# A decoder layer on one core: the first batch's projections read a centred x, and 10 products of zeros instead of 16 stand in front

## Chip, core and metric

The kernel runs on one core of one Trainium2 chip. The metric is the device time of one execution in microseconds (us), lower is better. Five engines with queues of their own work side by side and meet at semaphores: TensorE (PE, with its weight loads as PEld), VectorE (DVE), ScalarE (ACT), GpSimd (POOL) and SyncE (SP), which here issues the transfers.

## What is computed

The input x has 4 batches of 256 rows of 256 numbers. The layer adds three parts to it, each fed by a layer norm without weights. The change touches only the first part, and of it only batch 0.

```python
def _layernorm(x, axis=-1, eps=1e-05):
    m = jnp.mean(x, axis=axis, keepdims=True)
    v = jnp.var(x, axis=axis, keepdims=True)
    return (x - m) / jnp.sqrt(v + eps)
...
x = x + attn(_layernorm(x), Wqkv, Wo)       # 16 heads of 16, rotary angles on q and k, causal softmax
x = x + xattn(_layernorm(x), ctx, mask)     # softmax(x ctx^T / 16, masked) ctx
x = x + ffn(_layernorm(x), gate, w1, w2, w3, sw1, sw2, sw3)   # 8 experts, top 2, and a shared one
...
qkv = x @ Wqkv                              # in attn
q, k = _rope(q, cos, sin), _rope(k, cos, sin)   # products with cos and sin, then sums
```

## The kernel before, in words

A batch is two tiles of 128 rows (`t` = 0, 1). The work is cut into steps such as `qk.0` or `v.0`, and the table `ORDER` lists for each engine the order in which it takes its steps; each engine follows its list strictly, and semaphores hold a step until its inputs are there. Nothing else decides the order.

The steps that the change and the prediction touch stand at the very start:

- **Products of zeros.** As soon as POOL has written the tile `still` (L356), PE multiplies it with itself 16 times (`idle_products`, L904), 512 columns each. The results are never read. The steps `early.3` and `early.1` are three and one more of them.
- **Layer norm of batch 0.** DVE takes mean and variance of `res` (`ln1.0`: L591, L594, result `mv`). POOL makes from them `rstd` = (variance + eps)^-0.5 and `shift` = -mean x `rstd` (`ln_rstd`, L369 to L372). ACT writes the normalised x into `xn1`, one instruction for each tile (`ln1n.0`, L447).
- **Transposes.** PE turns `xn1` by four transposes into `bank0` (`xt.0`, L790), ACT copies that into `xt_s` (L435), and PE multiplies it by the weights: `qk.0` and `qk.1` for the q and k of the two tiles, `v.0` for v (all L796). Each f32 product is shown as two matmuls in the trace.
- **Rotary angles.** DVE multiplies the bank of `qk.n` by cosines (L646) and sines (L649, two instructions), POOL adds the two (`rot`, L391), ACT copies the sum (`sh.n`, L500, L501) and POOL takes remainders (L398, L401) into `stk`. PE then transposes `stk` (`tr.0` onwards, L947), and scores, softmax and values follow. DVE's `zero.0` (L623) is a fill of 1.76 us between its `qk.0` and `qk.1`.
- **v in three parts.** ACT writes the upper part of v from its bank as bf16 (`v.0`, L486); DVE subtracts it in the bank (L628); the middle and the low part follow in the steps `vm.0` (L490, L634).

The orders of the four engines up to there are these; DVE's `ln1.1` and ACT's `ln1n.1` belong to the layer norm of batch 1:

```text
PE:   (16 products of zeros) xt.0 early.3 qk.0 qk.1 early.1 v.0 xt.1 tr.0 tr.1 qk.2 tr.2 tr.3 m.0
DVE:  ln1.0 ln1.1 qk.0 zero.0 qk.1 v.0 ln1.2 kt.2 kt.3 qk.2 m.0
ACT:  ln1n.0 xt.0 ln1n.1 sh.0 v.0 xt.1 tr.0 tr.1 sh.1 vm.0
POOL: ln1.0 ln1.1 qk.0 sh.0 qk.1 ln1.2 sh.1
```

Of the kernel before, what the change touches and what calls it, by code (L numbers as in the profile page):

```python
# [5 lines left out]
ALU = mybir.AluOpType  # L6
ACT = mybir.ActivationFunctionType
# [7 lines left out]
P = 128  # L15
B, S, C = 4, 256, 256
NT = S // P
KC = C // P
H, DH = 16, 16
# [42 lines left out]
        w3.5 w3.6 w3.7 w3.8 ln2.3 w3.9 w3.10 w3.11 w3.12 w12.13 ln3.3 w3.13  # L62
    """,
    "ACT": """
        ln1n.0 xt.0 ln1n.1 sh.0 v.0 xt.1 tr.0 tr.1 sh.1 vm.0 w12.0 w12.1 tr.4 tr.5 sh.2 ln1n.2 sh.3 v.1 w12.2 w12.3
        mt.0 xt.2 w12.4 mt.1 vm.1 tr.8 tr.9 s.0 s.1 tr.12 tr.13 s.2 s.3 h.0 s.4 s.5 h.1 sh.4 s.6 w12.5 s.7 s.8 h.2 s.9
        s.10 s.11 h.3 mt.2 w12.6 tr.16 tr.17 s.12 s.13 sh.5 s.14 h.4 s.15 ot.0 v.2 tr.20 tr.21 s.16 s.17 ln1n.3 vm.2
        h.5 ln2n.0 s.18 s.19 t2.0 xt.3 s.20 h.6 xs.0 pt.0 sh.6 s.21 s.22 s.23 h.7 ln3n.0 mt.3 t3.0 tr.24 tr.25 sh.7
# [39 lines left out]
def decoder_layer(nc, x, ctx, ctx_t, mask, wqkv, wo, w1, w2, w3, cos, sin, out):  # L108
    with ExitStack() as es:
# [20 lines left out]
        res = sb("res", [P, B * NT, C])  # L130
# [3 lines left out]
        cos_t = sb("cos_t", [P, NT, DH // 2])  # L134
        sin_t = sb("sin_t", [P, NT, 2, DH // 2])
# [7 lines left out]
        pw = sb("pw", [P, 2])  # L143
# [83 lines left out]
        def x1_bank(b):  # L227

            return ps_out if b == 1 else ps_x1
# [117 lines left out]
        @block.gpsimd  # L347
        def _(eng):
            chain = [0]

            def link(ins):
                chain[0] += 1
                ins.then_inc(s["pool_chain"], 1)
                eng.wait_ge(s["pool_chain"], chain[0])

            eng.memset(still[:], 0.0).then_inc(s["still_ok"], 1)  # L356
            eng.memset(pw[:], -0.5)
            eng.memset(ident_b[:], 0.0)
            eng.memset(causal_b[:], 0.0)
            eng.memset(earlier[:], 1.0)  # L360
            link(eng.memset(ident[:], 0.0))
            eng.affine_select(out=ident[:], in_=ident[:], compare_op=ALU.not_equal, fill=1.0, base=0,
                              pattern=[[-1, P]], channel_multiplier=1).then_inc(s["const"], 1)

            def ln_rstd(n, b):
                eng.wait_ge(s[f"ln_mv{n}"], b + 1)
                if b >= 2:
                    eng.wait_ge(s[f"ln_xn{n}"], b - 1)
                link(eng.tensor_scalar(vare[:, b % 2, n, :], mv[:, b % 2, n, :, 1], EPS, None, ALU.add))  # L369
                link(eng.tensor_tensor(rstd[:, b % 2, n, :], vare[:, b % 2, n, :], pw[:], ALU.pow))  # L370
                link(eng.tensor_tensor(shift[:, b % 2, n, :], mv[:, b % 2, n, :, 0], rstd[:, b % 2, n, :], ALU.mult))
                eng.tensor_scalar(shift[:, b % 2, n, :], shift[:, b % 2, n, :], -1.0, None, ALU.mult).then_inc(s[f"ln_rstd{n}"], 1)  # L372

            for part, b in steps("POOL"):
                if part == "ln1":
                    ln_rstd(0, b)
                    if b == 0:
                        eng.affine_select(out=ident_b[:], in_=ident_b[:], compare_op=ALU.not_equal, fill=1.0, base=0,
                                          pattern=[[-1, P]], channel_multiplier=1)
                        eng.affine_select(out=earlier[:], in_=earlier[:], compare_op=ALU.is_gt, fill=0.0, base=0,  # L380
                                          pattern=[[1, E], [-1, E]], channel_multiplier=0)
                        eng.affine_select(out=causal_b[:], in_=causal_b[:], compare_op=ALU.is_ge, fill=NEG, base=0,
                                          pattern=[[-1, P]], channel_multiplier=1).then_inc(s["const"], 1)
                elif part == "qk":

                    n = b
                    eng.wait_ge(s["rope_ok"], n + 1)
                    if n >= 2:
                        eng.wait_ge(s["stk_hi"], 2 * (n - 1))
                        eng.wait_ge(s["stk_lo"], n - 1)  # L390
                    eng.tensor_tensor(rot[:, n % 2].rearrange("p g (a i) -> p a g i", a=2), rope_c[:], rope_s[:],  # L391
                                      ALU.add)\
                        .then_inc(s["rot_ok"], 1)
                elif part == "sh":

                    n = b
                    eng.wait_ge(s["stk_hi"], 2 * n + 1)
                    eng.tensor_tensor(stk[:, n % 2, 0:H, DH:2 * DH], rot[:, n % 2, 0:H, :], stk[:, n % 2, 0:H, 0:DH].bitcast(F32),  # L398
                                      ALU.subtract)
                    eng.wait_ge(s["stk_hi"], 2 * n + 2)  # L400
                    eng.tensor_tensor(stk[:, n % 2, H:2 * H, 2 * DH:3 * DH], rot[:, n % 2, H:2 * H, :],  # L401
                                      stk[:, n % 2, H:2 * H, 0:DH].bitcast(F32), ALU.subtract).then_inc(s["stk_lo"], 1)
                elif part == "tr" and b == 7:
                    eng.wait_ge(s["mask_in"], 16)
                    eng.tensor_scalar(mask_add[:], mask_u8[:], -1.0, -NEG, ALU.add, ALU.mult).then_inc(s["mask_ok"], 1)
                elif part == "h":

                    eng.wait_ge(s["p_hi"], b + 1)
                    eng.tensor_tensor(prob_lo[:, b % 2], prob[:, b % 2], prob_hi[:, b % 2], ALU.subtract)\  # L409
                        .then_inc(s["p_lo"], 1)  # L410
                elif part == "w12":

                    raw, hi, lo = up_weights(b)
                    w = "w1" if b < UPW else "w2"
                    eng.wait_ge(s[w + "_hi_ok"], b % UPW + 1)
                    eng.tensor_tensor(lo, raw, hi.bitcast(F32), ALU.subtract).then_inc(s[w + "_ok"], 1)
                elif part == "w3":
                    j = b
                    eng.wait_ge(s["w3_hi_ok"], b + 1)
                    eng.tensor_tensor(w3_lo[:, j], w3_raw[:, j], w3_hi[:, j].bitcast(F32), ALU.subtract)\  # L420
                        .then_inc(s["w3_ok"], 1)
                elif part == "ln2":
                    ln_rstd(1, b)
                elif part == "ln3":
                    ln_rstd(2, b)
# [3 lines left out]
        def _(act):  # L429
# [27 lines left out]
            for part, b in steps("ACT"):  # L457
# [23 lines left out]
                elif part == "v":  # L481

                    act.wait_ge(s["v_ps"], b + 1)
                    if b >= 2:
                        act.wait_ge(s["o_ps"], NG * (b - 1))
                    act.copy(v_st[:, b % 2, :, :, 0, 0:DH], x1_bank(b)[:].rearrange("p (t h d) -> p t h d", t=NT, d=DH))\  # L486
                        .then_inc(s["v_hi"], 1)
                elif part == "vm":
                    act.wait_ge(s["v_mid"], 2 * b + 1)
                    act.copy(v_st[:, b % 2, :, :, 1, 0:DH], x1_bank(b)[:].rearrange("p (t h d) -> p t h d", t=NT, d=DH))\  # L490
# [88 lines left out]
        def _(dve):  # L579
# [7 lines left out]
            def moments(b, n):  # L587
                if b >= 2:
                    dve.wait_ge(s[f"ln_rstd{n}"], b - 1)
                for t in range(NT):  # L590
                    ins = dve.bn_stats(stats[:, b % 2, n, t, :], res[:, NT * b + t, :])  # L591
                link(ins)
                for t in range(NT):
                    ins = dve.bn_aggr(mv[:, b % 2, n, t, :], stats[:, b % 2, n, t, :])  # L594
                ins.then_inc(s[f"ln_mv{n}"], 1)
# [21 lines left out]
            for part, b in steps("DVE"):  # L617
                if part == "ln1":
                    dve.wait_ge(s[f"x_in{b}"], 16)
                    moments(b, 0)  # L620
                elif part == "zero":

                    dve.memset(q_t[SLOT * b:SLOT * (b + 1), 1, :, 1 - b, :].bitcast(F32), 0.0)\  # L623
                        .then_inc(s["zero1_ok"], 1)
                elif part == "v":

                    dve.wait_ge(s["v_hi"], 2 * b + 1)
                    dve.tensor_tensor(x1_bank(b)[:].rearrange("p (t h d) -> p t h d", t=NT, d=DH),  # L628
                                      x1_bank(b)[:].rearrange("p (t h d) -> p t h d", t=NT, d=DH),
                                      v_st[:, b % 2, :, :, 0, 0:DH], ALU.subtract).then_inc(s["v_mid"], 1)  # L630
                elif part == "vm":

                    dve.wait_ge(s["v_hi"], 2 * b + 2)
# [3 lines left out]
                elif part == "qk":  # L637
# [5 lines left out]
                    if n:  # L643
                        dve.wait_ge(s["rot_ok"], n)
                    qk = qk_bank(n)[:].rearrange("p (a g i) -> p a g i", a=2, i=DH // 2)
                    dve.tensor_tensor(rope_c[:].rearrange("p a g i -> p (a g) i"), qk.rearrange("p a g i -> p (a g) i"),  # L646
                                      cos_t[:, t, None, :].broadcast_to([P, 4 * H, DH // 2]), ALU.mult)
                    for a in range(2):
                        ins = dve.tensor_tensor(rope_s[:, a], qk[:, 1 - a],  # L649
                                                sin_t[:, t, a, None, :].broadcast_to([P, 2 * H, DH // 2]), ALU.mult)  # L650
                    ins.then_inc(s["rope_ok"], 1)
                elif part == "m":
                    if b and b % FILLS == 0:
# [124 lines left out]
        def _(pe):  # L778
# [122 lines left out]
            def idle_products(bk, n):  # L901

                for _ in range(n):
                    pe.matmul(bk[:], still[:, 0:P], still[:], start=True, stop=True)  # L904

            out_tiles = [ps_tail[:, t * C:(t + 1) * C] for t in range(NT)]
            pe.wait_ge(s["still_ok"], 1)
            idle_products(ps_tail, 16)
            pe.wait_ge(s["const"], 1)
            for part, b in steps("PE"):  # L910
                if part == "xt":
# [167 lines left out]
```

## Time and profile before

| | |
|---|---|
| median of 3 runs | 268.79 us (268.69 to 268.83) |
| the profiled execution, its own time | 269.07 us |
| span of the core in it | 267.3 us |
| TensorE matmul (PE) busy | 256.1 us, 96% |
| ScalarE (ACT) busy | 171.5 us, 64% |
| VectorE (DVE) busy | 163.0 us, 61% |
| GpSimd (POOL) busy | 121.2 us, 45% |

The span is the part of the execution between the first and the last recorded work; what lies around it is 269.07 - 267.3 = 1.8 us. Busy shares are averages over stages with different limits, and the ends of pipelined matmuls are modelled. The chain of work that ended last tells for each moment which engine the end of the kernel hangs on; in it a piece lasts until the next one takes over.

### The profile page before, as it was taken

How to read it: one execution, taken by the hardware profiler on the slowest of the kernel's cores; microseconds unless marked ns; L12 is line 12 of the kernel's file. 1: busy time of each engine (PE TensorE's matmuls, PEld its weight loads, DVE VectorE, ACT ScalarE, POOL GpSimd, SP SyncE). 2: the span in 40 equal slices, each digit the busy share in tenths (PEclk: the TensorE clock that was granted, in tenths of full speed). 3: DMA queues.
4: the chain of work that ended last, by engine and by line, in shares of the span. 5: the costliest groups of instructions: out<-in, count | busy, mean ns of one | idle time of the engine just before them, and what ended most of it. 6: DMA issues, size and time to landing. Idle time of an engine off the chain costs nothing.

```text
span 267.3 us, 4780 instructions
## 1 busy us (share of the span) xinstructions
PE 256.1 (96%) x1766; PEld 204.0 (76%) x1766; DVE 163.0 (61%) x337; ACT 171.5 (64%) x288; POOL 121.2 (45%) x131
## 2 busy tenths in 40 slices
PE   7989989989999999999999999989999999999994
PEld 2457757868867878767788888878888887989884
DVE  3479975866868656766462765554644664654653
ACT  7389588989976999999988363268334452232220
POOL 4473754997868839696669066342120000000000
PEclk9999999999999999999999999999999999999999
DMA  7892000000002008000308700000000008700002
GB/s 250 308 405 83 1 2 2 1 6 0 2 0 78 5 0 276 5 4 0 83 2 239 193 0 1 2 0 4 0 0 0 2 32 266 216 0 0 2 1 78
DMA packets 11574, 17.07 MB, mean 64 GB/s; under 512 B 1616, under 2 KB 7952, under 8 KB 11552
## 3 DMA queue, kind: packets, MB, share of 16 engines
q1 hardware_dynamic: 11552, 16.77, 19.7%
q8 instruction: 14, 0.23, 0.3%
q14 instruction: 8, 0.07, 0.1%
HBM read 15.62 MB, written 1.08 MB: 62 GB/s over the span
## 4 chain that ended last, share of the span: by engine, by line
PE 76%; ACT 8%; issue 6%; DVE 5%; DMA 3%; POOL 2%; DVEq 0%; ACTq 0%; POOLq 0%
PE bank L783 25%; PE bank L894 12%; PE bank L796 11%; PE bank L947 4%; PE bank L837 4%; PE bank L790 3%; PE bank L861 3%; PE bank L904 3%; PE bank L823 2%; PE bank L816 2%; PE bank L841 2%; ACT q_t L511 2%; DMA comb_b<-comb_dram 1%; ACT q_t L510 1%; PE bank L818 1%
## 5 line engine op out<-in xcount | busy, mean ns | idle before, releaser
L409 POOL TENSOR_TENSOR prob_lo<-prob,prob_hi 128x1536 f16<-128x1536 f32 x16 | 50.3, 3147 | 8.7 <-ACT prob_hi L532 8.7
L783 PE MATMUL bank<-x_hi,w_hi 128*128 128x512 f32 x112 | 45.4, 406 | 0.3 <-DVE h_c L751 0.2
L783 PE MATMUL bank<-x_hi,w_lo 128*128 128x512 f32 x112 | 44.2, 395 | 0.0
L783 PE MATMUL bank<-x_lo,w_hi 128*128 128x512 f32 x112 | 44.1, 393 | 0.0
L765 DVE TENSOR_TENSOR h_lo<-h_c,h_hi 128x512 fp32r<-128x512 f32 x28 | 20.9, 751 | 27.2 <-ACT h_hi L575 27.2
L609 DVE TENSOR_REDUCE negm<-bank 128x2 f32<-128x512 f32 (+1 forms) x48 | 31.5, 684 | 5.1 <-PE bank L818 3.0
L894 PE MATMUL bank<-w_hi,h_hi 128*128 128x256 f32 x112 | 32.7, 292 | 0.5 <-DVE h_lo L765 0.5
L569 ACT ACTIVATE h_s<-bank 128x512 f32<-128x512 f32 x28 | 16.5, 595 | 24.8 <-PE bank L783 24.8
L575 ACT CAST h_hi<-h_c 128x512 fp32r<-128x512 f32 x28 | 17.2, 618 | 23.0 <-PE bank L894 14.1
L894 PE MATMUL bank<-w_lo,h_hi 128*128 128x256 f32 x112 | 31.7, 283 | 0.0
L894 PE MATMUL bank<-w_hi,h_lo 128*128 128x256 f32 x112 | 31.7, 283 | 0.0
L525 ACT ACTIVATE prob<-bank 128x512 f32<-128x512 f32 x48 | 27.2, 594 | 2.3 <-PE bank L841 2.0
L751 DVE TENSOR_TENSOR h_c<-bank,h_s 128x512 f32<-128x512 f32 x28 | 19.2, 687 | 14.3 <-ACT h_s L569 11.4
L783 PEld LDWEIGHTS bank<-x_hi,w_hi 128*128 128x128 f32 x112 | 21.1, 188 | 5.6 <-issue 0.9
L783 PEld LDWEIGHTS bank<-x_hi,w_lo 128*128 128x128 f32 x112 | 21.0, 188 | 5.0
L783 PEld LDWEIGHTS bank<-x_lo,w_hi 128*128 128x128 f32 x112 | 21.1, 188 | 4.0
L532 ACT CAST prob_hi<-prob 128x1536 f16<-128x1536 f32 x16 | 23.6, 1474 | 0.3
L837 PE MATMUL bank<-q_t,k_t 113*128 113x512 f32 (+1 forms) x64 | 22.7, 412 | 0.2 <-DMA q_t<-negm_t 0.2
L894 PEld LDWEIGHTS bank<-w_hi,h_hi 128*128 128x128 f32 x112 | 21.4, 191 | 1.7 <-DVE h_lo L765 1.1
L796 PE MATMUL bank<-wqkv_s,xt_s 128*128 128x512 f32 (+1 forms) x64 | 22.6, 488 | 0.0
L894 PEld LDWEIGHTS bank<-w_lo,h_hi 128*128 128x128 f32 x112 | 21.4, 191 | 0.5
L894 PEld LDWEIGHTS bank<-w_hi,h_lo 128*128 128x128 f32 x112 | 21.4, 191 | 0.0
(123 smaller groups left out, 538.7 us busy)
## 6 DMA issues: line engine op xcount, KB each, us to landing
w_raw<-w SPq DMA_DIRECT2D x3, 1792.0 KB, 8.6
comb_b<-comb_dram SPq DMA_DIRECT2D x8, 256.0 KB, 5.2
res<-x SPq DMA_DIRECT2D x4, 256.0 KB, 7.0
ctxt_s<-ctx_t SPq DMA_DIRECT2D x4, 256.0 KB, 6.5
ctx_s<-ctx SPq DMA_DIRECT2D x4, 256.0 KB, 6.6
out<-res SPq DMA_DIRECT2D x8, 128.0 KB, 3.1
comb_b<-comb_dram SPq DMA_DIRECT2D x4, 224.0 KB, 4.7
wqkv_s<-wqkv SPq DMA_DIRECT2D x1, 768.0 KB, 4.4
```

Source lines behind the costliest of these rows:

```text
L409: eng.tensor_tensor(prob_lo[:, b % 2], prob[:, b % 2], prob_hi[:, b % 2], ALU.subtract)\
L525: act.activation(prob[:, g % 2, i, :], ps_s[b % 2][:], ACT.Exp, scale=DH ** -0.5)\
L532: act.copy(prob_hi[:, b % 2], prob[:, b % 2]).then_inc(s["p_hi"], 1)
L569: act.activation(h_s[:, m % 2], h1_bank[h_pair(m)][:], ACT.Silu).then_inc(s["hs_ok"], 1)
L575: act.copy(h_hi[:, m % 2], h_c[:, m % 2]).then_inc(s["hhi_ok"], 1)
L609: dve.tensor_reduce(maxes, bk[:].rearrange("p (r k) -> p r k", r=maxes.shape[-1]), AX.X, ALU.max, negate=True).then_inc(s["sm_max"], 1)
L751: ins = dve.tensor_tensor(h_c[:, m % 2], h2_bank[h_pair(m)][:], h_s[:, m % 2], ALU.mult)
L765: dve.tensor_tensor(h_lo[:, m % 2], h_c[:, m % 2], h_hi[:, m % 2].bitcast(F32), ALU.subtract)\
L783: ins = pe.matmul(dst, a(k), c(k), start=(k == 0 and i == 0), stop=(k == kt - 1 and i == 2))
L796: ins = pe.matmul(dst, lhs(k), rhs(k), start=(k == 0), stop=(k == KC - 1))
L837: pe.matmul(ps_s[n % 2][:, c * w:(c + 1) * w], k_t[0:SHIFT + 1, b % 2, j, k0:k0 + P], q_t[0:SHIFT + 1, b % 2, j, :, k0:S], start=(c == 0), ...
L894: ins = pe.matmul(y_tile(t), a[:, m % 2, tok], c[:, j, :], start=(j == 0 and i == 0 and t % 2 == 0), stop=(j == FT - 1 and i == 2), skip_g ...
```

## The change

For batch 0 alone, x is no longer normalised ahead of the projections. DVE subtracts the mean from `res` itself, by two instructions behind `ln1.0`, and the transposes and projections run on this centred x. The factor `rstd` of each row is multiplied in where DVE and ACT read the banks: in the products with cosines and sines (`qk.0`, `qk.1`), in the bf16 copy of v (now two instructions instead of one) and in the subtraction behind it (two instead of one). POOL's `ln_rstd` for batch 0 ends with `rstd`, ACT's step `ln1n.0` is gone, and the row of products of zeros has 10 instead of 16. For batch 2, whose `rstd` goes into the same place, POOL waits until the readers of batch 0 are done.

```diff
     "ACT": """
-        ln1n.0 xt.0 ln1n.1 sh.0 v.0 xt.1 tr.0 tr.1 sh.1 vm.0 w12.0 w12.1 tr.4 tr.5 sh.2 ln1n.2 sh.3 v.1 w12.2 w12.3
+        xt.0 ln1n.1 sh.0 v.0 xt.1 tr.0 tr.1 sh.1 vm.0 w12.0 w12.1 tr.4 tr.5 sh.2 ln1n.2 sh.3 v.1 w12.2 w12.3
...
+                if n == 0 and b == 2:
+                    eng.wait_ge(s["rope_ok"], 2)
+                    eng.wait_ge(s["v_mid"], 1)
                 link(eng.tensor_scalar(vare[:, b % 2, n, :], mv[:, b % 2, n, :, 1], EPS, None, ALU.add))
-                link(eng.tensor_tensor(rstd[:, b % 2, n, :], vare[:, b % 2, n, :], pw[:], ALU.pow))
+                ins = eng.tensor_tensor(rstd[:, b % 2, n, :], vare[:, b % 2, n, :], pw[:], ALU.pow)
+                if n == 0 and b == 0:
+                    ins.then_inc(s["ln_rstd0"], 1)
+                    return
+                link(ins)
...
+                        act.wait_ge(s["ln_rstd0"], 1)
+                        for t in range(NT):
+                            ins = act.activation(v_st[:, 0, t, :, 0, 0:DH], parts[:, t], ACT.Identity,
+                                                 scale=rstd[:, 0, 0, t:t + 1])
+                        ins.then_inc(s["v_hi"], 1)
...
                     moments(b, 0)
+                    if b == 0:
+
+                        dve.wait_ge(s["ln_mv0"], 1)
+                        for t in range(NT):
+                            ins = dve.tensor_scalar(xn1[:, t, :], res[:, t, :], mv[:, 0, 0, t, 0:1], None, ALU.subtract)
+                        ins.then_inc(s["ln_xn0"], 1)
...
+                        for t in range(NT):
+                            ins = dve.scalar_tensor_tensor(out=parts[:, t], in0=parts[:, t], scalar=rstd[:, 0, 0, t:t + 1],
+                                                           in1=v_st[:, 0, t, :, 0, 0:DH], op0=ALU.mult, op1=ALU.subtract)
+                        ins.then_inc(s["v_mid"], 1)
...
+                    if n < NT:
+
+                        dve.wait_ge(s["ln_rstd0"], 1)
+                        r = rstd[:, 0, 0, t:t + 1]
+                        dve.scalar_tensor_tensor(out=rope_c[:].rearrange("p a g i -> p (a g) i"),
+                                                 in0=qk.rearrange("p a g i -> p (a g) i"), scalar=r, in1=cos_b,
+                                                 op0=ALU.mult, op1=ALU.mult)
+                        for a in range(2):
+                            ins = dve.scalar_tensor_tensor(out=rope_s[:, a], in0=qk[:, 1 - a], scalar=r, in1=sin_b[a],
+                                                           op0=ALU.mult, op1=ALU.mult)
...
             pe.wait_ge(s["still_ok"], 1)
-            idle_products(ps_tail, 16)
+            idle_products(ps_tail, 10)
```

The instruction rows of VectorE from the moments of batch 0 to those of batch 2, before (`res` is x, `mv` mean and variance, `bank` a bank of PSUM):

```order
L591 BN_STATS stats<-res 128x6 x2
L594 BN_AGGR mv<-stats 128x2 x2
...
L646 TENSOR_TENSOR rope_c<-bank,cos_t 128x512
L649 TENSOR_TENSOR rope_s<-bank,sin_t 128x256 x2
L623 MEMSET q_t 64x8x256
...
L628 TENSOR_TENSOR bank<-bank,v_st 128x512
```

The same stretch of VectorE in the changed kernel:

```order
L606 BN_STATS stats<-res 128x6 x2
L609 BN_AGGR mv<-stats 128x2 x2
L640 TENSOR_SCALAR xn<-res,mv 128x256 x2
...
L679 SCALAR_TENSOR_TENSOR rope_c<-bank,rstd,cos_t 128x512
L683 SCALAR_TENSOR_TENSOR rope_s<-bank,rstd,sin_t 128x256 x2
L644 MEMSET q_t 64x8x256
...
L655 SCALAR_TENSOR_TENSOR bank<-bank,rstd,v_st 128x256 x2
```

Two subtractions have come in behind the moments of batch 0, ahead of those of batch 1; the products of `qk.0` and `qk.1` have a second multiplication, and the one subtraction of v has become two.

ScalarE from its start to the second part of q, before:

```order
L454 CAST q_t<-still 64x8x256 x2
L447 ACTIVATE xn<-res,shift,rstd 128x256 x2
L435 COPY xt_s<-bank 128x512
...
L500 CAST stk<-rot 128x32x16
L501 CAST stk<-rot 128x16x32
L486 CAST v_st<-bank 128x32x16
```

The same stretch of ScalarE in the changed kernel:

```order
L461 CAST q_t<-still 64x8x256 x2
L442 COPY xt_s<-bank 128x512
L454 ACTIVATE xn<-res,shift,rstd 128x256 x2
L515 CAST stk<-rot 128x32x16
L516 CAST stk<-rot 128x16x32
L500 ACTIVATE v_st<-bank,rstd 128x16x16 x2
```

The first pair of normalisations is gone, so that the copy of the transposes is the first thing behind the fills; the pair that is left is that of batch 1. The cast of v has become two activations.

## Rows read from the trace of the kernel before

**Rows 1.** The page's busy time: us, share, instructions.

```profile
PE 256.1 (96%) x1766; PEld 204.0 (76%) x1766; DVE 163.0 (61%) x337; ACT 171.5 (64%) x288; POOL 121.2 (45%) x131
```

**Rows 2.** The chain that ended last, 0 to 60 us: start, us, what.

```profile
1.36 6.42 PE bank L904 x16
...
9.01 2.00 PE bank L796 x4
...
11.10 0.69 DVE rope_c L646
11.79 0.67 DVE rope_s L649 x2
...
12.54 1.28 POOL rot L391
...
16.01 1.09 PE bank L947 x8
17.10 1.72 PE bank L796 x4
...
21.55 0.87 PE bank L947 x8
...
22.82 0.23 PE bank L818
```

**Rows 3.** Timeline, 1 to 9 us: start, us, engine, instruction, idle before.

```profile
1.30 0.45 SPq L301 DMA_DIRECT2D wqkv_s<-wqkv  x1
...
4.47 0.25 DVE L594 BATCH_NORM_AGGREGATE mv<-stats 128x2 f32<-128x6 f32 x2
...
5.12 0.71 POOL L370 TENSOR_TENSOR rstd<-vare,pw 128x2 f32<-128x2 f32 x1
5.18 0.15 PEld L904 LDWEIGHTS bank<-still 128*128 128x128 bf16 x1 [0.28 <-issue]
...
6.47 1.09 ACT L447 ACTIVATE xn<-res,shift,rstd 128x256 f32<-128x256 f32 x2 [0.57 <-POOL shift L372]
...
6.89 0.15 PEld L904 LDWEIGHTS bank<-still 128*128 128x128 bf16 x1 [0.28 <-issue]
...
7.19 0.10 PEld L904 LDWEIGHTS bank<-still 128*128 128x128 bf16 x1 [0.15 <-issue]
...
7.70 0.63 PE L790 MATMUL bank<-ident,xn 128*128 128x128 f32 x4
...
8.37 0.59 ACT L435 COPY xt_s<-bank 128x512 f32<-128x512 f32 x1 [0.81 <-PE bank L790]
```

**Rows 4.** Windows of PE: us, busy (x), granted clock, DMA share, GB/s.

```profile
6.40:6.80 0.40, 0.40 (x2) 1.00 0.96 394
```

**Rows 5.** The page's transfers: KB each, us to landing.

```profile
wqkv_s<-wqkv SPq DMA_DIRECT2D x1, 768.0 KB, 4.4
```

**Rows 6.** Timeline, 15 to 20 us, columns as in rows 3.

```profile
15.38 0.58 ACT L435 COPY xt_s<-bank 128x512 f32<-128x512 f32 x1
...
16.70 0.58 ACT L510 CAST q_t<-bank 64x512 fp32r<-64x512 f32 x1 [0.74 <-PE bank L947]
...
19.29 1.29 DVE L662 CAST k_t<-bank 128x512 fp32r<-128x512 f32 x2 [1.97 <-PE bank L947]
```

**Rows 7.** Instructions by line: count, busy us, mean ns, idle before.

```profile
L649 DVE TENSOR_TENSOR rope_s<-bank,sin_t 128x256 f32<-128x256 f32 x16 | 5.9, 412 | 0.0
...
L708 DVE SCALAR_TENSOR_TENSOR res<-bank,xs_rec,res 128x256 f32<-128x256 f32 x8 | 3.5, 478 | 3.5 <-PE bank L796 3.5
...
L612 DVE MEMSET stk<- 128x1024 f32 x1 | 0.9, 912 | 1.1 <-PEq L1073 1.1
...
L738 DVE TENSOR_TENSOR g_gt<-g_gt,bank 128x256 f32<-128x256 f32 x2 | 0.8, 422 | 0.1
...
L546 ACT ACTIVATE tail_t<-bank,valid 128x512 f32<-128x512 f32 x4 | 2.8, 689 | 1.0 <-PE bank L790 1.0
L486 ACT CAST v_st<-bank 128x512 bf16<-128x512 f32 x4 | 2.5, 612 | 0.0
```

More of the change, by code:

```diff
@@ L485, in _ @@
                         act.wait_ge(s["o_ps"], NG * (b - 1))
-                    act.copy(v_st[:, b % 2, :, :, 0, 0:DH], x1_bank(b)[:].rearrange("p (t h d) -> p t h d", t=NT, d=DH))\
-                        .then_inc(s["v_hi"], 1)
+                    parts = x1_bank(b)[:].rearrange("p (t h d) -> p t h d", t=NT, d=DH)
+                    if b:
+                        act.copy(v_st[:, b % 2, :, :, 0, 0:DH], parts).then_inc(s["v_hi"], 1)
+                    else:
+                        act.wait_ge(s["ln_rstd0"], 1)
[3 more added lines that the diff above has]
+                        ins.then_inc(s["v_hi"], 1)
                 elif part == "vm":
@@ L627, in _ @@
                     dve.wait_ge(s["v_hi"], 2 * b + 1)
-                    dve.tensor_tensor(x1_bank(b)[:].rearrange("p (t h d) -> p t h d", t=NT, d=DH),
-                                      x1_bank(b)[:].rearrange("p (t h d) -> p t h d", t=NT, d=DH),
-                                      v_st[:, b % 2, :, :, 0, 0:DH], ALU.subtract).then_inc(s["v_mid"], 1)
+                    parts = x1_bank(b)[:].rearrange("p (t h d) -> p t h d", t=NT, d=DH)
+                    if b:
+                        dve.tensor_tensor(parts, parts, v_st[:, b % 2, :, :, 0, 0:DH], ALU.subtract)\
+                            .then_inc(s["v_mid"], 1)
+                    else:
+                        for t in range(NT):
+                            ins = dve.scalar_tensor_tensor(out=parts[:, t], in0=parts[:, t], scalar=rstd[:, 0, 0, t:t + 1],
+                                                           in1=v_st[:, 0, t, :, 0, 0:DH], op0=ALU.mult, op1=ALU.subtract)
+                        ins.then_inc(s["v_mid"], 1)
                 elif part == "vm":
@@ L645, in _ @@
                     qk = qk_bank(n)[:].rearrange("p (a g i) -> p a g i", a=2, i=DH // 2)
[L646 to L650, printed above, removed]
+                    cos_b = cos_t[:, t, None, :].broadcast_to([P, 4 * H, DH // 2])
+                    sin_b = [sin_t[:, t, a, None, :].broadcast_to([P, 2 * H, DH // 2]) for a in range(2)]
+                    if n < NT:
[7 more added lines that the diff above has]
+                                                           op0=ALU.mult, op1=ALU.mult)
+                    else:
+                        dve.tensor_tensor(rope_c[:].rearrange("p a g i -> p (a g) i"),
+                                          qk.rearrange("p a g i -> p (a g) i"), cos_b, ALU.mult)
+                        for a in range(2):
+                            ins = dve.tensor_tensor(rope_s[:, a], qk[:, 1 - a], sin_b[a], ALU.mult)
                     ins.then_inc(s["rope_ok"], 1)
```

## The prediction

> **What bounds the kernel now.** I read the page first: PE is busy for 96% of the span [rows 1], so a change pays only if it moves work on PE's path or a wait in it. The edit sits in the first 17 us, where that share is not true, so the second view is the chain that ended last, from 0 us [rows 2]. The reader should see that PE carries it through the zeros, the transposes and `early.3` up to 9.01 us; that the four matmuls of `qk.0` then hand it to DVE (11.10), POOL (12.54), ACT and POOL again; and that it comes back to PE with the transposes `tr.0` at 16.01. From there nearly every piece is PE, or something that PE itself released. So the question is how much earlier `qk.0` starts, and whether the chain from there to 16.01 keeps its length.
>
> The third view is the timeline of 1 to 9 us [rows 3]. The moments of batch 0 end at 4.47 + 0.25 = 4.72. Then POOL makes `rstd` and `shift`, ACT normalises from 6.47 to 7.56, and the transposes begin at 7.70. Two things release them almost together: the normalised x, and the end of the 16 products, the last of which ends near 7.6. Both are moved by the change.
>
> The same rows show PE's clock. The weight load of each product goes out as the product before it begins. The load at 5.18 is the eleventh of 16, the last two come at 6.89 and 7.19. From the eleventh to the fifteenth, at 6.89, are four spacings of 0.43 us, and 512 columns in 0.43 us is the lower level, 1.2 GHz; after 7.1 it is 2.4 GHz, since the same 512 columns take 0.23 later in the chain's last row shown [rows 2]. The granted clock in the windows reads 1.00 all the while [rows 4], so it does not show this start; the spacings do. The load of 7.19 comes 0.30 behind that of 6.89, which places the rise: t at 1.2 and 0.30 - t at 2.4 columns a ns make 512 for t = 0.17, so it rose at 7.06, after 5.7 us of products without a gap.
>
> **The change, part by part.** The sum is made for the start of `qk.0`, 9.01 before.
>
> 1. *Ten products.* The eleventh load stands at 5.18, when the tenth product begins, so the tenth ends at 5.18 + 0.43 = 5.61.
>
> 2. *Centred x.* DVE starts two subtractions at 4.72 and a semaphore step of 0.05 to 0.1. The trace has no 128x256 subtraction of a scalar. From below a fill of 1024 numbers takes 0.91 [rows 7], so 256 take 0.23 and two 0.46; from above the two-tensor operation of this shape takes 0.42, two 0.84. That gives 5.25 to 5.65, and 0.1 to reach PE. I take 5.55, nearer the upper row, because both are 256 numbers of real reading. By the Trainium skill (VectorE: DVE Perf Modes, the perf-mode tier table) `tensor_scalar` on f32 in SBUF runs at twice the rate of `tensor_tensor`; by that rule the pair takes about 0.5, and the ten products, not the subtraction, open the transposes. The sum hardly feels which holds. Transposes begin at 5.65 (5.6 to 5.8), against 7.70.
>
> 3. *The transposes run before the clock rises.* Eight transposes take 0.87 at 2.4 GHz [rows 2], 0.11 each, so four cost 0.44 there and 0.88 at 1.2 GHz. Before, ACT's copy began 8.37 - 7.70 = 0.67 behind the first [rows 3]; now 0.67 + 0.44 = 1.11, so at 6.76. With its 0.59 and 0.05 for the handover, `xt_s` stands at 7.40.
>
> 4. *`early.3`.* PE reaches its three products at 5.65 + 0.88 = 6.53. The first takes 0.43 (to 6.96), the second crosses the rise at 7.06 and ends at 7.22, the third at 7.44. So `qk.0` starts at about 7.46, both inputs being level there as they were at 9.01. The weights were asked for at 1.30 [rows 3] and landed 4.4 later, at 5.7 [rows 5]. Term: 9.01 - 7.46 = **1.55 us earlier**.
>
> 5. *A second multiplication in `qk.0`.* DVE's products with cosines and sines become three-operand ones that read a bank. The only such row of this size is 478 ns for 256 numbers, against 412 for the two-tensor one [rows 7]: +0.06 each. Three of them lie on the chain: **+0.18**. From below it is nothing (same elements, same bank); from above double the two extra on `rope_c`, +0.3.
>
> 6. *`qk.1` and the fill.* Behind `qk.0` DVE runs its fill and `qk.1`, +0.18 again, and that feeds POOL's second `rot`, which is not on the chain before 17 us: nothing.
>
> 7. *v on ACT, two activations for one cast.* The cast takes 0.61 and an activation out of a bank 0.69 [rows 7]. Above, the pair of normalisations takes 1.09 [rows 3]; below, two halves of an activation out of a bank (0.69 for 512 numbers) take 0.7. So +0.1 to +0.5. It delays the copy for `xt.1`, which ended at 15.38 + 0.58 = 15.96, and behind that ACT waited 0.74 for PE's `tr.0` [rows 6]. PE wants that copy only at `qk.2`, 17.10 [rows 2]. Cover 0.74 and 1.1 against 0.5: nothing. Without the cover, 0.5.
>
> 8. *v on DVE.* Two three-operand subtractions of 0.48 stand for one of 512 numbers, and ACT's end is up to 0.5 later. Even with both counted whole on top, and twice the 0.18 of steps 5 and 6, DVE falls 0.96 + 0.5 + 0.36 = 1.8 us behind the shifted schedule; its wait ahead of `kt.2` is 1.97 [rows 6]. Nothing.
>
> 9. *POOL and ACT.* POOL drops two tiny operations, ACT two activations off the end of batch 0's norm. The removed ACT work lay in step 2's path and is counted there. `rstd` comes at 5.83 [rows 3], and is wanted by DVE only after 9.5.
>
> Sum: -1.55 + 0.18 = **-1.37 us**. Behind `tr.0` every releaser in the chain is an engine that is itself driven by it, so I expect the shift to arrive at the end whole. Against the profiled execution's own time, 269.07, that makes 267.70, and its span of 267.3, that of the table above, becomes about 265.9. That execution stands 0.28 above the median of the runs, 268.79; the same shift there gives **267.4**.
>
> **Rivals.**
>
> *A. The clock rises late.* Before, the rise followed 5.7 us of products alone. Now four transposes stand inside that stretch. If they do not hold up the activity as products do, the rise comes later. `early.3` then ends at 6.53 + 1.28 = 7.81 and `qk.0` starts at 7.85 at 1.2 GHz, its four matmuls taking 0.86 each for 0.43. Its result reaches DVE at 7.85 + 3.44 + 0.28 (what the chain's 2.00 has over 4 x 0.43) + 0.1 = 11.67, less half of what lies between the rise and 11.3. Before it was 11.10, and 0.18 is still to be paid. It breaks even for a rise at 9.8. A rise at 9 gives 268.4; at 9.8, 268.8; at 11.3 or later `qk.0` is 0.75 late, and the time is **269.5**, slower; beyond 13 the matmuls of `qk.1` and v come too late for `tr.0` as well and it can be 270 or more. For it speaks that PE's work in that stretch is no longer of one kind; against it that PE has no gap in either. The Trainium skill speaks for it (TensorE: Matmul & The Clock Gate, Part 4: PE-mode transpose): it says that a transpose doesn't count as busy in the way a matmul does. No row of before can tell, since there the rise came ahead of the first transpose.
>
> *B. The clock rises earlier.* The moment is seen once. If it rises by 5.2, the transposes cost 0.67, `xt_s` is there at 5.65 + 0.67 + 0.64 = 6.96, `early.3` ended before, and `qk.0` starts at 7.0: 2.0 - 0.18 = 1.8 gained, **267.0**.
>
> *C. The gain is lost on the way.* A wait on something that keeps its own time, a transfer, or an engine's slack used up by steps 7 and 8. The long waits ahead of 20 us are all on engines; transfers issued in the first microseconds are the only fixed ones. If ACT's v costs over 0.74 more, or DVE falls back by over 1.97, the rest goes on PE's path: half of the gain lost, **268.1**. If all is lost, 268.8.
>
> *D. The subtraction is the bound.* At double the upper row, 1.7 for the pair, transposes start at 6.5 and `qk.0` at about 8.1: **268.1**.
>
> **How the numbers follow.** The forecast, within 267.1 to 267.7, has 0.62. B has 0.10. A has 0.17, split as its rise falls before 9, between 9 and 10.8 and beyond: 0.05 faster, 0.06 the same, 0.06 slower. C and D together 0.11: 0.06 faster, 0.04 the same, 0.01 slower by extra work with nothing gained. 0.2% of 268.79 is 0.54 us, about what a measurement of this kernel can tell from no change: faster means below 268.25. So faster 0.83, same 0.10, slower 0.07. The range runs from B's 266.9 to 268.7, which holds the forecast, B, C and D and the milder half of A.
>
> **What the changed profile would show.** Weight loads of zeros end after ten, with the first transposes at 5.6 to 5.8 and about 0.2 us apart instead of 0.11; DVE's two subtractions between 4.8 and 5.65; the copy to `xt_s` near 6.8; `qk.0` near 7.5 with its loads 0.43 apart (0.86 is rival A); `rope_c` near 9.6, taking about 0.75; `tr.0` near 14.6. ACT would still wait before `tr.0`, and DVE before `kt.2`. If those hold and the end is not 1.4 earlier, step "whole" failed and rival C is the place to look. What would make me wrong most simply is the clock.

## The result, and the profile after

The changed kernel takes 267.07 us, median of 6 runs (266.63 to 267.46); the kernel before 268.78, median of 6 (268.69 to 269.03), beside it. The ratio is 0.993, 95% interval 0.992 to 0.994. It is 1.7 us faster, where the forecast said 1.4 (267.4). Note the spread: 0.8 us in 6 runs, where the kernel before has 0.3. One run of the kernel before, of 496.32 us, and one of pz, of 280.71 us at a mean granted clock of 0.853, were disturbed and are left out below.

The profiled execution took 266.84 us, its span 265.1. The page's line of busy time, answering to [rows 1], shows ScalarE with less work and VectorE with more:

```profile
PE 253.3 (96%) x1757; PEld 203.1 (77%) x1760; DVE 164.2 (62%) x340; ACT 170.7 (64%) x287; POOL 121.1 (46%) x129
```

The timeline of the changed kernel in its first microseconds, with the columns of [rows 3]:

```profile
3.90 0.15 PEld L943 LDWEIGHTS bank<-still 128*128 128x128 bf16 x1 [0.28 <-issue]
4.31 0.32 PEld L943 LDWEIGHTS bank<-still 128*128 128x128 bf16 x2 [0.27 <-issue]
...
4.53 0.25 DVE L609 BATCH_NORM_AGGREGATE mv<-stats 128x2 f32<-128x6 f32 x2
4.81 0.62 DVE L640 TENSOR_SCALAR xn<-res,mv 128x256 f32<-128x256 f32 x2
...
5.57 0.63 PE L829 MATMUL bank<-ident,xn 128*128 128x128 f32 x4 [0.45 <-DVE xn L640]
...
6.23 0.59 ACT L442 COPY xt_s<-bank 128x512 f32<-128x512 f32 x1 [0.34 <-PE bank L829]
...
6.87 3.70 PE L835 MATMUL bank<-wqkv_s,xt_s 128*128 128x512 f32 x8
...
8.96 0.75 DVE L679 SCALAR_TENSOR_TENSOR rope_c<-bank,rstd,cos_t 128x512 f32<-128x512 f32 x1 [1.12 <-issue]
```

The reader should see three things. The last two weight loads of zeros stand together behind 4.31, where at 0.43 us apart they would stand at 4.33, 4.75 and 5.18: the clock rose at about 4.3, not at 7.06 as before. PE then stood idle for 0.45 us, and what ended that was VectorE's centred x, not the ten products. And the four transposes took 0.63, as in [rows 3], at 2.4 GHz. So the loads of `qk.0` stand at 6.87, 2.14 us earlier than before; VectorE's first product with its result, at 8.96 for 11.10, is earlier by the same 2.14.

The chain that ended last, in the changed kernel, from GpSimd's sum for `qk.0` on; it answers to [rows 2]:

```profile
10.58 1.27 POOL rot L398
...
14.04 1.09 PE bank L986 x8
15.13 1.72 PE bank L835 x4
```

`tr.0` begins at 14.04 instead of 16.01: 1.97 earlier, 0.17 of the 2.14 being lost between. The span is 2.2 shorter, so the shift arrives whole and 0.2 more, which is less than what the stretch behind `tr.0` differs by from trace to trace (250.8 to 251.4 us over the traces below in which only the start was changed). The waits that were to cover v are smaller and still there, against [rows 6]:

```profile
14.73 0.58 ACT L525 CAST q_t<-bank 64x512 fp32r<-64x512 f32 x1 [0.51 <-PE bank L986]
...
17.33 1.29 DVE L701 CAST k_t<-bank 128x512 fp32r<-128x512 f32 x2 [1.23 <-PE bank L986]
```

### The profile page after: what moved, and what is told of

It reads as the page before. It is cut to its first block, busy times and chain, and to the rows that moved or that the text cites. A ratio compares the mean times of both kernels' runs of the same rounds, so it can differ in the third digit from the quotient of the medians.

```text
span 265.1 us, 4767 instructions
## 1 busy us (share of the span) xinstructions
PE 253.3 (96%) x1757; PEld 203.1 (77%) x1760; DVE 164.2 (62%) x340; ACT 170.7 (64%) x287; POOL 121.1 (46%) x129
## 4 chain that ended last, share of the span: by engine, by line
PE 70%; ACT 8%; issue 6%; DVE 5%; DMA 3%; POOL 2%; DVEq 0%; POOLq 0%; ACTq 0%
PE bank L822 23%; PE bank L933 12%; PE bank L835 11%; PE bank L986 4%; PE bank L876 4%; PE bank L829 3%; PE bank L900 3%; PE bank L862 3%; PE bank L855 2%; PE bank L880 2%; ACT q_t L526 2%; DMA comb_b<-comb_dram 1%; ACT q_t L525 1%; PE bank L857 1%; ACT prob L540 1%
## 5 line engine op out<-in xcount | busy, mean ns | idle before, releaser
L804 DVE TENSOR_TENSOR h_lo<-h_c,h_hi 128x512 fp32r<-128x512 f32 x28 | 20.3, 731 | 27.2 <-ACT h_hi L590 27.2
```

What stands on the lines that cost most here:

```text
L804: dve.tensor_tensor(h_lo[:, m % 2], h_c[:, m % 2], h_hi[:, m % 2].bitcast(F32), ALU.subtract)\
```

## The experiments

Each kernel is the changed one with the edit shown, unless said. Kernels of one group shared a chip and the runs of the kernel before, whose medians were 268.81, 268.81, 268.81 and 268.74. Times are medians, with lowest and highest.

### The moment of the rise: the changed kernel again

No edit. First:

> The changed kernel a second time, for another look at the moment at which the clock rises. Theory 1 (the moment of the rise moves from run to run and the ten products leave it open to that): the rise falls somewhere between 4.3 and 8.2 us; qk.0 starts near 6.9 if it falls by 5, near 7.5 if it falls at 7.06, near 7.9 if at 8.2; the runs spread over about 0.8 us where those of the kernel before spread over 0.3; median 267.1. Theory 2 (the changed kernel brings the rise forward by its pattern of work): the rise is at 4.3 to 4.4 again, qk.0 at 6.87, all runs within 0.3 us of one another.

Second, in a later group:

> The changed kernel once more on the chip of these three, for the comparison and for one more look at the moment of the clock's rise: 266.6 to 267.6, median 266.9 to 267.1; qk.0 starts between 6.8 and 7.9, and the end moves with it one to one.

| run | time | profiled | rise near | `rope_c` of `qk.0` starts | `tr.0` starts |
|---|---|---|---|---|---|
| changed | 267.07 (266.63 to 267.46) | 266.84 | 4.3 | 8.96 | 14.04 |
| again | 266.84 (266.63 to 267.63) | 266.70 | 4.1 | 8.86 | 13.94 |
| again2 | 267.15 (266.61 to 267.31) | 267.15 | 7.2 | 9.48 | 14.56 |

The third is the forecast's own case. Timeline of PE and its loads in again2:

```profile
4.75 0.15 PEld L943 LDWEIGHTS bank<-still 128*128 128x128 bf16 x1 [0.28 <-issue]
...
5.61 1.09 PE L829 MATMUL bank<-ident,xn 128*128 128x128 f32 x4
6.28 0.36 PEld L943 LDWEIGHTS bank<-still 128*128 128x128 bf16 x2
...
6.49 1.17 PE L943 MATMUL bank<-still 128*128 128x512 bf16 x3
6.74 0.58 ACT L442 COPY xt_s<-bank 128x512 f32<-128x512 f32 x1 [0.84 <-PE bank L829]
...
6.92 0.15 PEld L943 LDWEIGHTS bank<-still 128*128 128x128 bf16 x1 [0.28 <-issue]
...
7.50 3.60 PE L835 MATMUL bank<-wqkv_s,xt_s 128*128 128x512 f32 x8
...
9.48 0.75 DVE L679 SCALAR_TENSOR_TENSOR rope_c<-bank,rstd,cos_t 128x512 f32<-128x512 f32 x1 [1.80 <-issue]
```

Here the loads of zeros keep 0.43 apart, the transposes take 1.09 instead of 0.63, and the three products 1.17 instead of 0.81: the clock rises only near 7.2 (the last two products, 1024 columns, take from 6.92 to 7.50). Forecast were transposes at 5.65 (here 5.61), ACT's copy at 6.76 (6.74), `qk.0` at 7.46 (7.50), `rope_c` near 9.6 (9.48), `tr.0` near 14.6 (14.56). So the same kernel runs with either moment of the rise. Theory 2 falls and theory 1 holds, though one rise, near 4.1, lies just ahead of its 4.3 to 8.2: all 16 runs span 266.61 to 267.63, with median 267.08.

One number of again2 does not fit. `tr.0` is 16.01 - 14.56 = 1.45 earlier than before, as forecast, but the end is earlier by more: the span is 265.4 for 267.3, and the time lies 1.66 under the median before. The stretch behind `tr.0` is 250.8 us here, 251.3 in the trace of before, and 251.1 and 251.0 in the two with the early rise. So an early rise is worth 0.5 to 0.6 us at `tr.0`, but only 0.3 to 0.45 between these three times; the rest is the difference from trace to trace behind `tr.0`. In the chains it arises far behind the change: ScalarE's `h_hi` begins at 163.38 before and at 161.89 in again2, 1.49 earlier, a piece of 12 matmuls of PE at 229.54 and 227.66, 1.88 earlier. Its cause stays open.

### How many products in front

The edits are the number in `idle_products(ps_tail, 10)`, and for before_z10 that number in the kernel before.

> The changed kernel with 16 products of zeros in front again instead of 10; all else as changed. Theory 1 (what is gained is the start of qk.0, and the products bound it once the centred x is early): the 16 products end near 7.6 with a rise at 7.06, qk.0 near 8.95, and with 0.18 for the three-operand products the time is 268.9 to 269.0; with a rise at 4.35 they end near 6.35, qk.0 at 7.65, time 267.8. Rival (the gain comes from less work on ScalarE and GpSimd, not from the ten): 267.1 as with ten.

> The kernel before with 10 products instead of 16 and nothing else: normalised x as before. Theory 1: x is ready at 7.6, so PE stands idle from 5.1 to 5.6 until 7.6; if the clock is up by then and stays up, qk.0 starts at 9.0 and the time is 268.8; if it is not up at 7.6, transposes and qk.0 run at 1.2 GHz and it is 269 to 270. Rival (the ten are what gains, whatever x waits for): 267.1 to 267.5.

> The changed kernel with 6 products of zeros. They end at 3.9, the centred x is ready at 5.5, so PE is idle for 1.6 us ahead of the transposes. Theory 1a (the rise needs PE's work ahead of it): the rise comes after the transposes, qk.0 starts at 7.4 to 7.9 and runs in part at 1.2 GHz, its matmuls 0.86 apart, time 267.6 to 269.5. Theory 1b (the rise comes at its own moment, whatever PE did): same as with ten, 267.1.

> The changed kernel with 12 products of zeros. If the rise falls early (near 4.3) they end near 5.5, level with the centred x, and qk.0 is as with ten, 6.9; with a rise at 7.06 they end at 6.5, transposes from 6.5, qk.0 near 7.9. So the fast executions are as fast as with ten, 266.6, and the slow ones later: median 267.1 to 267.4, highest 268.0. Rival (two products more make the rise earlier or surer, which pays for them): median under 267.0.

> The changed kernel with 8 products of zeros, ending at 4.8 at 1.2 GHz, so that PE is idle for 0.7 us ahead of the transposes. Theory (the rise needs a stretch of work without a long gap, and six leave one of 1.5 us): between six (268.3) and ten (267.1), spread over 1.5 us. Rival (a gap of 0.7 us costs nothing): as ten, 266.6 to 267.6, median 267.1.

| kernel | products | time | ratio to before, interval |
|---|---|---|---|
| z16 | 16 | 267.96 (267.78 to 268.69) | 0.9965, 0.9952 to 0.9978 |
| z12 | 12 | 267.42 (267.02 to 267.89) | 0.9951, 0.9939 to 0.9963 |
| again | 10 | 266.84 (266.63 to 267.63) | 0.9932, 0.9920 to 0.9944 |
| z8 | 8 | 267.06 (266.70 to 267.53) | 0.9936, 0.9924 to 0.9948 |
| z6 | 6 | 268.31 (266.68 to 269.07) | 0.9979, 0.9965 to 0.9993 |
| before_z10 | 10, x normalised first | 270.09 (268.82 to 271.24) | 1.0046, 1.0031 to 1.0062 |

Neither part alone gives the whole. The ten products without the early x cost 1.3 us; the early x behind 16 products gains 0.85 of the 1.7 to 2.0 that both give. z16's profiled run was its slowest, 268.69, with the rise near 6.5 and transposes at 7.36; its other four, 267.78 to 268.02, are where the expectation puts an early rise. The rival, 267.1 by relief of ScalarE and GpSimd alone, falls. The two need each other: the early x pays in full only if few products stand in front of it, and fewer products pay only if x is there when they end.

Windows of PE in before_z10: us, busy (x), granted clock, DMA share, GB/s.

```profile
6.00:7.00 1.00, 0.00 (x0) 1.00 1.09 436
7.00:8.00 1.00, 0.20 (x1) 0.76 0.98 409
8.00:9.00 1.00, 1.00 (x5) 0.50 1.03 423
9.00:10.00 1.00, 1.00 (x4) 0.50 1.03 423
10.00:11.00 1.00, 1.00 (x3) 0.54 0.58 212
11.00:12.00 1.00, 1.00 (x4) 1.00 0.45 135
```

The ten products end at about 5, x is ready at 7.8, and after 2.8 us of idle time the clock reads 0.50, the 1.2 GHz level, until nearly 11: the transposes take 1.09 instead of 0.63, and the first matmuls of `qk.0` begin 0.85 apart instead of 0.43. In this trace the clock had risen near 4.1, by the spacing of its loads, and the granted clock shows the fall. Six of its eight runs have such a mean clock, 0.991 to 0.994; the fastest (268.82, at 0.997) and the slowest (271.24, at 1.0) do not and have no trace. Rival A priced just such a `qk.0` at 1.2 GHz for the changed kernel; here it comes from the gap, not from the transposes.

z6 has the gap too, 1.3 us. Its timeline:

```profile
5.38 1.09 PE L829 MATMUL bank<-ident,xn 128*128 128x128 f32 x4 [1.27 <-DVE xn L640]
...
7.54 4.73 PE L835 MATMUL bank<-wqkv_s,xt_s 128*128 128x512 f32 x8
8.40 0.34 PEld L835 LDWEIGHTS bank<-wqkv_s,xt_s 128*128 128x128 f32 x1 [0.52 <-issue]
9.25 0.34 PEld L835 LDWEIGHTS bank<-wqkv_s,xt_s 128*128 128x128 f32 x1 [0.52 <-issue]
9.96 0.19 PEld L835 LDWEIGHTS bank<-wqkv_s,xt_s 128*128 128x128 f32 x1 [0.38 <-issue]
```

The loads of `qk.0` stand 0.85 apart up to 9.25 and then 0.43: the rise came at about 9.8. One of its 11 runs was 266.68, as good as any with ten, so here too chance has a part. z8, with PE idle for 0.5 us ahead of the transposes, is level with ten: theory and rival had 267.1 to 268.3 and 267.1, and the rival is right. z12 is 0.3 to 0.6 slower, as expected at the median; but none of its six runs came near the 266.6 expected where the rise is early (the lowest is 267.02).

### Is the centred x the bound?

```diff
+                        for t in range(NT):
+                            dve.tensor_scalar(tail[:, t, :], res[:, t, :], mv[:, 0, 0, t, 0:1], None, ALU.subtract)
                         for t in range(NT):
                             ins = dve.tensor_scalar(xn1[:, t, :], ...
```

> The changed kernel with the two subtractions of the mean preceded by two more of the same shape into a tile that nobody reads at that time, so that the centred x comes one pair later (the pair was seen to take 0.62 us). Theory (the centred x, not the ten products, opens the transposes when the clock rises early): x ready 0.5 to 0.6 later, transposes at 6.0 to 6.1 instead of 5.5, and qk.0, tr.0 and the end all later by the same 0.5 to 0.6; time 267.4 to 267.6. Rival (the ten products are the bound, as the forecast had it for a rise at 7.06): under 0.3 later, 267.1 to 267.2.

```profile
6.08 0.63 PE L831 MATMUL bank<-ident,xn 128*128 128x128 f32 x4 [0.77 <-DVE xn L642]
```

267.32 (266.94 to 267.49), ratio 0.9942 (0.9930 to 0.9954), just under the expected 267.4 to 267.6. In its trace the rise falls near 4.7, transposes begin at 6.08 instead of 5.57, and `tr.0` at 14.55 instead of 14.04: 0.51 for 0.51. In the trace the theory holds. The medians differ by 0.2 to 0.5 from those of the changed kernel. Executions with a late rise, in which the ten products are the bound, could absorb part of the delay; no such trace of sub2 was taken, so this is not shown. VectorE's pair of subtractions takes 0.62 and is the bound when the rise is early.

### Do transposes hold up the clock?

pz (control) and tz wait for the identity tile before they start; pz then has 8 products of zeros, tz this:

```diff
-            idle_products(ps_tail, 10)
             pe.wait_ge(s["const"], 1)
+            for _ in range(16):
+                pe.transpose(ps_tail[:, 0:P], ident[:], ident[:])
```

> The changed kernel with its 10 products of zeros replaced by 16 f32 transposes of the identity tile, which fill the same stretch up to about 5.8 us from the moment at which that tile is there, 2.4. If transposes hold up PE's activity as products do (the forecast's step on the transposes), the clock rises as in pz beside it, and the time is that of pz within 0.3. If they do not (rival A's mechanism), the rise comes later than in pz, behind the transposes: qk.0 with its matmuls 0.86 apart, time 0.5 to 2 us above pz, 268 to 269.5.

> Control for tz: the changed kernel with 8 products of zeros that also start only when the identity tile is there, at 2.4, and end near 5.8. A rise between 5.3 and 9 us, transposes in part at 1.2 GHz, qk.0 between 7.2 and 8.0; time 267.3 to 268.2.

Timeline of PE in tz, and the transposes of `xt.0` in pz:

```profile
3.41 2.77 PE L949 MATMUL bank<-ident 128*128 128x128 f32 x12
...
5.97 0.76 PE L829 MATMUL bank<-ident,xn 128*128 128x128 f32 x4
```

```profile
5.90 1.06 PE L829 MATMUL bank<-ident,xn 128*128 128x128 f32 x4
```

tz takes 267.58 (267.05 to 268.13, 6 runs), ratio 0.9955 (0.9943 to 0.9967); pz 267.52 (267.26 to 267.92, 4 runs), ratio 0.9953 (0.9940 to 0.9967): level. In tz's trace nothing but f32 transposes ran on PE ahead of 6.5 us. The last twelve of the sixteen begin 0.21 apart, from 3.41 to 5.97, the lower level (the forecast's step 3 has 0.22 each there and 0.11 at the upper), and the four of `xt.0` took 0.76, between 1.09 and 0.63, so the clock rose among them, near 6.2; in pz's trace they took 1.06 and it rose near 7.9. In these runs f32 transposes brought the rise no later than products did. By the sentence of the Trainium skill that the forecast set against the change (TensorE: Matmul & The Clock Gate, Part 4: PE-mode transpose), by which a transpose doesn't count as busy in the way a matmul does, the rise in tz should have come later than in pz; it didn't, and here the measurement decides.

### The second multiplication, and shorter chains

tabs lets GpSimd multiply the deviation into the tables of cosines and sines, so that VectorE's products have two operands again:

```diff
+                    link(ins)
+                    eng.wait_ge(s["tab_in"], 32)
+                    for t in range(NT):
+                        r = rstd[:, 0, 0, t:t + 1]
+                        eng.tensor_scalar(cos_r[:, t, :], cos_t[:, t, :], r, None, ALU.mult)
+                        ins = eng.tensor_scalar(sin_r[:, t], sin_t[:, t], r, None, ALU.mult)
                     ins.then_inc(s["ln_rstd0"], 1)
...
```

> The changed kernel, with the reciprocal deviation of batch 0 multiplied into the small tables of cosines and sines by GpSimd (four operations of 8 and 16 numbers, in its idle time behind 6 us), so that VectorE reads the banks of qk.0 and qk.1 with two-tensor products as before the change. Theory (step 5: the three-operand products cost 0.18 on the chain): qk.0's products take 1.44 from start to the sum on GpSimd instead of 1.62, tr.0 and the end 0.18 earlier, time 266.7 to 266.9 where the changed kernel has 266.9 to 267.1. Rival (the second multiplication costs nothing on the path): same as the changed kernel.

266.57 (266.38 to 266.92, 4 runs), ratio 0.9916 (0.9902 to 0.9929), beside again2's 267.15. From VectorE's first product to GpSimd's sum it is 9.01 to 10.45, 1.44, against 8.96 to 10.58, 1.62: the 0.18 of step 5, to the hundredth. The time is just under the expected 266.7 to 266.9, and the medians differ by 0.6; what the other 0.4 is, perhaps the moment of the rise in its four runs, is not shown.

rot0 lets VectorE make the sum of `qk.0`:

```diff
                     ins.then_inc(s["rope_ok"], 1)
+                    if n == 0:
+                        dve.wait_ge(s["rope_ok"], 1)
+                        dve.tensor_tensor(rot[:, 0].rearrange("p g (a i) -> p a g i", a=2), rope_c[:], rope_s[:],
+                                          ALU.add).then_inc(s["rot_ok"], 1)
...
-                elif part == "qk":
+                elif part == "qk" and b:
```

> The changed kernel, and in it the sum of the two rotary products of qk.0 is made by VectorE (a two-tensor operation of 512 numbers, 0.69) instead of GpSimd (1.27), since this sum lies on the chain from qk.0 to tr.0. Theory (nothing but this chain holds tr.0): tr.0 and the end 0.5 to 0.6 earlier than in the changed kernel, 266.4 to 266.6. Rival (VectorE's fill and qk.1, now 0.7 later, or ScalarE's v, become the bound): no gain or a loss, 266.9 to 267.5.

> The kernel rot0 again, for a look at one of its slow executions (7 of 12 were near 268.8 with a mean granted clock of 0.991 to 0.994). Theory (the clock falls where PE stands idle ahead of tr.0 or m.0 and works below full share): the granted clock reads 0.50 for 3 to 5 us somewhere between 12 and 25 us, and the projections or transposes there take twice as long. Rival (it falls elsewhere, at the softmax of 30 to 40 us or at the end): the 0.50 stands there.

> As rot0b, a second look, since about half of the executions fall into the slow kind: 0.50 for 3 to 5 us between 12 and 25 us if slow, no window under 1.00 ahead of the last 10 us if at 266.5 to 267.1.

In 28 runs (groups of 12, 8 and 8; medians 268.65, 267.67 and 266.83) there are two clusters: 15 between 266.34 and 267.25, all with a mean granted clock of 0.998 or more, and 13 between 268.52 and 269.24, all with 0.991 to 0.994. rot0b's profile is one of the 13; windows of PE:

```profile
16.00:18.00 2.00, 1.60 (x10) 1.00 1.12 433
18.00:20.00 2.00, 0.92 (x6) 1.00 1.00 423
20.00:22.00 2.00, 2.00 (x11) 0.52 0.62 262
22.00:24.00 2.00, 2.00 (x12) 0.63 0.04 8
24.00:26.00 2.00, 2.00 (x15) 1.00 0.00 0
```

The clock falls at about 20 and is back near 23.5, and rot0c's trace shows the same windows. Before it fell, PE was idle in two stretches, 0.91 and 0.57 us. `tr.0` is earlier by 0.8 in the first trace of rot0 (13.26; 0.6 of it by the shorter chain), but VectorE is later with its fill, `qk.1`, v and the moments of batch 2, and it ends up feeding GpSimd late: in both traces PE waited a further 0.57 for `stk`. In rot0b:

```profile
18.51 0.63 PE L859 MATMUL bank<-k_t,q_t 112*128 112x128 f32 x4 [0.91 <-issue]
...
19.94 1.89 PE L990 MATMUL bank<-ident,stk 128*128 128x128 f32 x8 [0.57 <-POOL stk L408]
```

In the first trace the chain that ended last no longer runs through `tr.0`, but through VectorE's fill and the moments of batch 2:

```profile
11.42 1.76 DVE q_t L644
...
15.98 0.26 DVE mv L609 x2
...
17.93 0.70 POOL stk L405
18.63 0.70 POOL stk L408
...
19.37 1.09 PE bank L990 x8
20.46 0.40 PE bank L859 x4
```

The last of these stands at 20.46 in the changed kernel's chain too: the lead of 0.8 is gone.

PE is busy for 2.52 of 16 to 20 us in rot0b, and for 3.09 in the changed kernel. It is 2.52 in the first trace of rot0 too, where the clock did not fall: the same work meets either outcome. One thing sets the traces apart: in the first the clock had risen ahead of the transposes of `xt.0` (0.63, at 5.40), in rot0b and rot0c only among them (1.00, at 5.61 and 5.63), and the whole stretch stands 0.6 us later. Three traces can't tell whether that decides the fall. That the idle time is the cause was not tried by itself, but best takes much of it away (PE is busy for 3.10 of the 4 us): it is rot0 with VectorE's fill of 1.76 us moved to ScalarE, which copies zeros there in a step of its own. The lines of the table, shortened:

```diff
     "ACT": """
-        xt.0 ln1n.1 sh.0 v.0 xt.1
+        xt.0 zero.0 ln1n.1 sh.0 v.0 xt.1
...
     "DVE": """
-        ln1.0 ln1.1 qk.0 zero.0 qk.1 v.0
+        ln1.0 ln1.1 qk.0 qk.1 v.0
```

> The kernel rot0 (sum of the rotary products of qk.0 on VectorE), with VectorE's fill of 1.76 us between qk.0 and qk.1 moved to ScalarE, which waits 2.8 us behind its first copy. Theory (rot0 gained little since VectorE had become the bound up to kt.2, and its slow executions were drops of the clock in PE's longer idle time there): without the fill tr.0 is 0.6 and kt.2 0.6 earlier than in the changed kernel, no execution has a mean clock under 0.995, time 266.2 to 266.6. Rival (any shift of this stretch makes the clock drop): some executions near 268.8 again.

> The kernels tabs and best together. Theory: their gains add, 266.0 to 266.4; the chain from qk.0 to tr.0 is 0.75 to 0.8 shorter than in the changed kernel. Rival: GpSimd's work for the tables or ScalarE's fill delays something, no better than best.

best takes 266.62 (265.87 to 266.78, 4 runs), ratio 0.9911 (0.9896 to 0.9926), and none of the 8 runs of the two has a clock under 0.999. With rot0's share, 15 good runs of 28, eight good ones in a row would come about once in 150, so the drops are gone with the idle time, though not in a test of that alone. best_tabs takes **266.12** (265.73 to 266.85, 4 runs), ratio 0.9901 (0.9885 to 0.9917): it beats both kernels, the changed one beside it by 1.0 us, over four runs. `tr.0` begins at 13.21 in it, and the chain from the start of `qk.0` to there is 6.44 us where the changed kernel has 7.17.

## Why the forecast came out as it did

The direction held, and so did the mechanism, an earlier `qk.0` whose shift reaches the end (z16, before_z10 and sub2 show it); the time lies in the range. The size was 1.37 for 1.7, and one step failed. The lower end of its range is called B's 266.9, where B itself works out 267.0.

- **Steps 3 and 4, the clock rises at 7.06.** This is the step that failed. The forecast took the rise from the one trace of before as if it were a property of the program. It is not: it fell at about 4.3, 4.1 and 7.2 in three traces of the same kernel. With 7.06 the term is 1.55, and again2 shows 11.10 - 9.48 = 1.62; with 4.3 it is 2.14. Less the 0.17 lost on the chain, 2.14 makes 266.8 from the median before, and the profiled execution took 266.84. That is not the whole miss: again2, with the forecast's own moment, is at 267.15 and not at 267.4, by the stretch behind `tr.0`, and how many of the 16 runs had an early rise isn't known, as only three have a trace. Rival B had the mechanism (`qk.0` at 7.0, time 267.0) and was given 0.10, though nothing in the trace spoke for the one moment over the other. The runs of the kernel before spread half as widely (a standard deviation of 0.16 us over 73, for 0.33 over the 16). That would follow if an early rise gained it nothing, its x being ready only at 7.6; but only one trace of it was taken, so this is argued and not shown.
- **Step 1.** The ten products were over by 5.12 in the profiled run (5.57 less the idle 0.45), for 5.61, for the same reason.
- **Step 2.** 0.62 for the pair, from 4.81; 5.43 for 5.55. Between the two bounds, and clear of the lower one. By the rule of the Trainium skill (VectorE: DVE Perf Modes, the perf-mode tier table) that `tensor_scalar` on f32 in SBUF runs at twice the rate of `tensor_tensor`, the forecast's estimate for the pair was about 0.5; the trace's 0.62 lies between that and the 0.84 of the upper row. But "the sum hardly feels which holds" was wrong: with an early rise this pair is the bound, and sub2 passes 0.51 of it to `tr.0`.
- **Step 5.** +0.18 for +0.18, shown by tabs.
- **Steps 6 to 8, hidden.** ScalarE's two activations of v take 0.85 for 0.61, inside the bounds; its wait before `q_t` shrank from 0.74 to 0.51, VectorE's from 1.97 to 1.23. Nothing went on the path. rot0 shows what happens once VectorE's cover is spent: the 0.8 at `tr.0` are gone by 20.5 us. Its better cluster is still 0.35 faster than the changed kernel (median 266.73 for 267.08); if the clock falls only in runs with a late rise, as in its three traces, that cluster holds the early ones, and most of the 0.35 is the early rise (the changed kernel's two early traces are of 266.70 and 266.84). This is not shown.
- **The shift arrives whole.** It did: 1.97 at `tr.0`, 2.2 at the end; in again2 1.45 and 1.9.
- **Rival A** did not occur in the changed kernel. Its price was right in kind (before_z10 pays 1.3 us, z6 loses 1.2 of the gain), but its cause was wrong: in tz transposes brought the rise, and in before_z10 the clock fell in idle time.
- **Rival C** did not occur. **Rival D**'s price did not either, as the pair took 0.62 and not 1.7; but its mechanism, the subtraction as the bound, is what the profiled execution shows (transposes at 5.57, behind 0.45 of waiting for it), because the rise was early.

## What to carry to other kernels

A moment read once from one trace, above all that of the clock's rise, is a draw and not a constant: price the change for an early and a late one before choosing, and look at how far the runs of the new kernel spread. Filler work ahead of a critical wait must be sized to the wait: too much delays it (z16, +0.9 us), too little lets the clock fall or keeps it from rising (z6, +1.2 us; before_z10, +1.3 us). And when a chain is shortened by giving work to another engine, look at what that engine feeds next: rot0 gained at `tr.0` and lost 2 us in nearly half of its runs.

## What was not expected of the hardware

- TensorE's rise from 1.2 to 2.4 GHz fell at 4.1, 4.3 and 7.2 us in three executions of one program.
- Idle for 2.8 us ahead of 7.8, the clock read 0.50 from 8 to 10.9; with PE busy for 2.52 of 4 us, it read 0.52 in the next two in two traces of rot0 and 1.00 in the third; by the mean clock this befell 13 of 28 runs.
- The granted clock reads 1.00 at the start even while products stand 0.43 us apart; only the spacing shows the lower level there.
- With f32 transposes as PE's only work from 2.5 us on, the clock rose near 6.2 us; with bf16 products in their place it rose near 7.9, one trace each.
